# Vision tower block on one core: value store and placements ahead of a later image load in SyncE's loop

## The chip, the core and the metric

The kernel runs on one core of a Trainium2 chip. The metric is the device time of one launch in microseconds. The core has TensorE (PE: matrix products, with PEld its weight loads), VectorE (DVE), ScalarE (ACT), GpSimd (POOL) and SyncE (SP); SyncE only issues transfers here and waits on semaphores. A time is given as the median of the runs.

## What is computed

A patch embedding, one attention layer with twelve heads and one feed-forward layer with exact GELU, over 128 images of 16 patches and one class token, width 192:

```python
w = einsum('po,eco->ecp', pinv, proj_weight)            # patch weights resized
h = einsum('bcipjq,ecpq->bije', patches(x), w) + proj_bias
h = concatenate([cls_tok, h], axis=1)                   # 17 tokens an image
h = h + attention(layernorm(h))                         # 12 heads of 16
h = h + gelu(layernorm(h) @ in_weight.T + in_bias) @ out_weight
```

Everything is float32.

## The kernel before, in words

The 128 images are worked in G = 8 groups of 16 images: 256 patch tokens, TILES = 2 tiles of 128. Group i's attention is worked in round i of a loop that every engine writes out by hand; round i also projects group i + 1, embeds group i + 2 and finishes the feed-forward layer of group i - 1 and the second product of group i - 2. An engine keeps the order in which its instructions stand; semaphores join the engines.

Image tiles: `x_s` has XSLOTS = 3 slots of 768 KB. `load_x(g)` (L204 to L207) waits until the group that had the slot is embedded (`pe_embed`) and issues one transfer. Tiles 0, 1 and 2 are loaded at the start by SyncE, 3 and 4 by ScalarE, and 5, 6 and 7 by SyncE in its loop, rounds 0, 1 and 2.

Values: TensorE projects the values of a group, VectorE adds their bias into `v_tok` (`values`, L869, semaphore `dve_val`; in the trace `v_tok` is a part of `wt_s`). `place_v(g)` (L226 to L237) on SyncE waits for them and stores them in DRAM (L228, 192 KB). Then it waits until the products of the group before the last are done (`pe_pv`, for g of 2 and more) and the store has landed (`v_stored`), and issues twelve transfers of 16 KB (L235), one for each head. These lay the values out by heads in `vbd`, which has room for two groups. The landing of all twelve is `v_in`, on which TensorE waits ahead of the first product of attention weights and values of the group (`pv`, in the trace `a_ps<-vbd,pT`).

SyncE's loop (L253 to L261), round i: store the output of group i - 2 (L257) once VectorE has finished it, load image tile i + 5, place the values of group i + 1. All these transfers go through one hardware queue, that of SyncE. The values of group 0 are placed ahead of the loop.

TensorE in round 1: scores of group 1's first half, turns and output projection, transposes of the first half (`p_transposes`, L345), one projection (`project_group`), `pv` of the first half, scores of the second half, transposes of the context (`c_transposes`, L368), values of group 2 (`project_v`), turns of the second normalised tile (L302, L303), transposes of the second half, one projection, `pv` of the second half, and the first feed-forward product (`ffn1`). VectorE in round 1: maxima and differences of the scores (L831, L834), residual and statistics, the normalisation (L818), the context of the first half (L850), maxima of the second half. ScalarE: exponentials (L632), the copy of the context (L645, L646), the GELU (L685), whose table is loaded ahead of it.

Of the kernel before, what the change touches and what calls it, by code (L numbers as in the profile page):

```python
# [31 lines left out]
G = B // GB  # L32
# [18 lines left out]
def vit_tower(nc, xt, wt, pinvt, pbias, cls, wqkv, bqkv, bv, wout, bout, win, bin_, w2, ident, hmask, v_dram, vcls_dram,  # L51
              out_p, out_c):
    with ExitStack() as ctx:
# [148 lines left out]
        @block.sync  # L202
        def _(sp):
            def load_x(g):  # L204
                if g >= XSLOTS:
                    sp.wait_ge(pe_embed, TILES * (g - XSLOTS + 1))
                sp.dma_start(x_s[:, g % XSLOTS], xt[g]).then_inc(x_in[g % XSLOTS], 16)  # L207

            for k in range(OC):
                sp.dma_start(wt_s[:, k], wt[:, k]).then_inc(w_in[k], 16)  # L210
                sp.dma_start(pinv_s[:, k], pinvt[:, k]).then_inc(w_in[k], 16)  # L211
            def load_spread(rows):
                for r in rows:
                    sp.dma_start(spread[:, r, :], (cls, pbias, bout, bv)[r].partition_broadcast(P)
                                 ).then_inc(spread_in[r // 2], 16)

            load_x(0)
            sp.dma_start(wqkv_raw[:, 0], wqkv[:, 0]).then_inc(wqkv_in, 16)
            sp.dma_start(wqkv_raw[0:EB, 1], wqkv[0:EB, 1]).then_inc(wqkv_in, 16)
            sp.dma_start(wqkv_raw[EB:P, 1], wqkv[EB:P, 2]).then_inc(wqkv_in, 16)  # L220
            load_spread((0, 1))
            load_x(1)
            load_spread((2, 3))
            load_x(2)

            def place_v(g):  # L226
                sp.wait_ge(dve_val, g + 1)
                sp.dma_start(v_dram[g].rearrange("(t p) e -> p t e", p=P), v_tok).then_inc(v_stored, 16)  # L228
                if g >= 2:
                    sp.wait_ge(pe_pv, STEPS * (g - 1))  # L230
                sp.wait_ge(v_stored, 16 * (g + 1))
                for h in range(HH):
                    for hf in range(2):
                        at = hf * EH + h * DK
                        sp.dma_start(vbd[h * NT:h * NT + NP, g % 2, :, hf, h * DK:(h + 1) * DK],  # L235
                                     v_dram[g].rearrange("(b t) e -> t b e", t=NP)[:, :, at:at + DK]
                                     ).then_inc(v_in[g % 2], 16)  # L237

            sp.wait_ge(pe_fold, 4)
            sp.dma_start(win_raw[:, 0], win[:, 0]).then_inc(win_in, 16)  # L240
            sp.dma_start(win_raw[0:EB, 1], win[0:EB, 1]).then_inc(win_in, 16)
            sp.dma_start(win_raw[EB:P, 1], win[EB:P, 2]).then_inc(win_in, 16)

            sp.wait_ge(dve_cls_val, 1)
            sp.dma_start(vcls_dram, vcls[:]).then_inc(vcls_stored, 16)
            sp.wait_ge(pool_zero, 1)
            sp.wait_ge(vcls_stored, 16)
            for h in range(HH):

                sp.dma_start(vbd[h * NT + NP:h * NT + NT, :, :, :, h * DK:(h + 1) * DK].rearrange(  # L250
                    "p r b f d -> p (r b f) d"), vcls_dram.rearrange(
                        "i (f d) -> (i f) d", f=2)[:, h * DK:(h + 1) * DK].unsqueeze(0)).then_inc(vcls_in, 16)
            place_v(0)  # L253
            for i in range(G + 2):
                if i >= 2:
                    sp.wait_ge(dve_out, TILES * (i - 1))
                    sp.dma_start(out_p[i - 2], os_[:, i % 2]).then_inc(out_done[i % 2], 16)  # L257
                if i + 5 < G:
                    load_x(i + 5)
                if i + 1 < G:  # L260
                    place_v(i + 1)  # L261
            sp.wait_ge(dve_out, TILES * G + 1)
            sp.dma_start(out_c, osc[:]).then_inc(out_done[2], 16)
            sp.wait_ge(out_done[0], 16 * (G // 2))
            sp.wait_ge(out_done[1], 16 * (G // 2))
            sp.wait_ge(out_done[2], 16)
# [873 lines left out]
```

## Time and profile before

| | |
|---|---|
| median of 3 runs | 221.72 us |
| lowest, highest | 221.23, 223.18 us |
| the profiled execution | 223.42 us, span 221.6 us |
| TensorE busy | 207.9 us (94%) |
| VectorE, ScalarE, GpSimd busy | 151.3, 105.7, 33.9 us |
| moved by transfers | 17.52 MB, mean 79 GB/s |

The span runs from the first to the last instruction; all times in views count from its start in us. "Busy" of TensorE is from modelled ends of pipelined products. In the rows, `L235` is a line of the kernel, `a<-b` says what is written from what, `x12` how many instructions, and a bracket behind an entry gives the idle time ahead of it and what ended it.

### The profile page before, as it was taken

The page shows a single profiled execution, that of the slowest core. Times are in us where ns is not written, and L with a number is a line of the kernel's source. Part 1 is how long each engine was busy: PE and PEld are TensorE (multiplying, and loading weights), DVE is VectorE, ACT ScalarE, POOL GpSimd, SP SyncE. Part 2 cuts the span into 40 slices and gives each one's busy share as a digit, 9 for nine tenths or more (in the row PEclk, how much of TensorE's full clock was granted, in tenths as well). Part 3 has the DMA queues.
Part 4 walks back from the last instruction along what each step waited for, and adds up shares of the span by engine and source line. Part 5 has one row for each costly group of instructions (what it writes and reads, how often), then busy time and mean ns, then how long its engine had stood idle before and what let it go on. Part 6 is the DMA issues. An engine that isn't in the chain of part 4 may idle for free.

```text
span 221.6 us, 5668 instructions
## 1 busy us (share of the span) xinstructions
PE 207.9 (94%) x2267; PEld 190.0 (86%) x2267; DVE 151.3 (68%) x397; ACT 105.7 (48%) x236; POOL 33.9 (15%) x42
## 2 busy tenths in 40 slices
PE   7999899997779899999999999999999998889994
PEld 3777899895679799999999999999999898779894
DVE  1004388987858696969696969696968788576634
ACT  2002043342515940794079308931894596366470
POOL 9000169230103001300130013000300000101000
PEclk9999999999969999999999999999999999999999
DMA  6998671645432300622220122012200121010011
GB/s 170 350 371 263 221 255 29 183 50 170 45 132 46 29 34 5 182 25 50 47 27 0 37 50 26 1 40 50 24 3 36 38 26 12 0 40 0 0 40 53
DMA packets 35546, 17.52 MB, mean 79 GB/s; under 512 B 27840, under 2 KB 32832, under 8 KB 35520
## 3 DMA queue, kind: packets, MB, share of 16 engines
q1 hardware_dynamic: 34464, 14.77, 26.3%
q10 hardware_dynamic: 1056, 2.38, 3.2%
q8 instruction: 18, 0.29, 0.6%
q14 instruction: 8, 0.07, 0.1%
HBM read 13.88 MB, written 3.27 MB: 77 GB/s over the span
## 4 chain that ended last, share of the span: by engine, by line
PE 62%; DVE 10%; SPq 9%; DMA 8%; ACT 5%; issue 3%; POOL 1%; DVEq 0%; ACTq 0%
PE d L271 40%; PE v L271 7%; SPq L235 5%; PE a_ps L271 5%; PE s_ps L271 4%; DMA wqkv_raw<-wqkv 4%; DMA v_dram<-wt_s 3%; PE a_ps L368 2%; ACT pinv_s L685 2%; PE a_ps L345 2%; SPq L210 2%; SPq L211 2%; DMA vbd<-v_dram 1%; ACT gl_hi L689 1%; PE v L302 1%
## 5 line engine op out<-in xcount | busy, mean ns | idle before, releaser
L1064 POOL TENSOR_TENSOR rstd<-ve,mhalf 128x2 f32<-128x2 f32 (+1 forms) x18 | 12.6, 702 | 169.3 <-DVE ve L812 169.2
L271 PE MATMUL d<-xT,win_s 128*128 128x256 f32 x230 | 29.5, 284 | 1.3 <-DVE wt_s L927 0.8
L271 PEld LDWEIGHTS d<-xT,win_s 128*128 128x128 f32 x230 | 27.6, 188 | 2.6 <-issue 1.0
L919 DVE TENSOR_TENSOR gl_lo<-pinv_s,gl_hi 128x512 fp32r<-128x512 f32 (+1 forms) x26 | 17.6, 681 | 17.6 <-ACT gl_hi L689 17.6
L271 PE MATMUL d<-wf,x_s 128*128 128x192 f32 x156 | 28.0, 331 | 0.9 <-DVE wf L884 0.9
L271 PEld LDWEIGHTS d<-wf,x_s 128*128 128x128 f32 x156 | 25.0, 190 | 2.1 <-DVE wf L884 1.3
L632 ACT ACTIVATE pexp<-ssub 128x408 f32<-128x408 f32 x16 | 8.7, 544 | 37.3 <-DVE ssub L834 37.2
L271 PE MATMUL d<-w_s,gl_hi 128*128 128x384 f32 x90 | 21.2, 350 | 0.7 <-ACT gl_hi L689 0.7
L271 PE MATMUL d<-xT,wqkv_s 128*96 128x256 f32 (+1 forms) x150 | 21.6, 289 | 0.0
L860 DVE TENSOR_SCALAR kbd<-kT,mask_s 96x544 f32<-96x544 f32 x48 | 21.1, 507 | 0.0
L685 ACT ACTIVATE pinv_s<-d,bin_s 128x256 f32<-128x256 f32 x46 | 19.1, 466 | 2.4 <-PE d L271 2.2
L271 PEld LDWEIGHTS d<-xT,wqkv_s 128*96 128x96 f32 x150 | 18.2, 162 | 0.3 <-issue 0.2
L689 ACT ACTIVATE gl_hi<-pinv_s 128x512 fp32r<-128x512 f32 (+1 forms) x26 | 16.2, 623 | 0.8
L271 PEld LDWEIGHTS d<-w_s,gl_hi 128*128 128x128 f32 x90 | 15.2, 189 | 1.3 <-ACT gl_hi L689 1.0
L271 PE MATMUL s_ps<-kbd,qT 96*32 96x102 f32 x512 | 15.8, 262 | 0.3 <-ACT qT L649 0.3
L636 ACT ACTIVATE pT<-a_ps 102x512 f32<-102x512 f32 x15 | 8.9, 594 | 14.8 <-PE a_ps L345 14.8
L271 PE MATMUL a_ps<-vbd,pT 102*32 102x96 f32 x480 | 13.1, 249 | 2.9 <-DMA vbd<-v_dram 2.2
L271 PEld LDWEIGHTS a_ps<-vbd,pT 102*32 102x32 f32 x480 | 9.8, 109 | 5.9 <-issue 3.8
L271 PEld LDWEIGHTS s_ps<-kbd,qT 96*32 96x32 f32 x512 | 12.7, 112 | 1.8 <-issue 1.3
L879 DVE TENSOR_TENSOR wqkv_s<-wqkv_raw,wqkv_s 128x1152 fp32r<-128x1152 f32 x1 | 1.4, 1359 | 17.9 <-ACT wqkv_s L702 17.9
L271 PE MATMUL d<-w_s,gl_lo 128*128 128x192 f32 x90 | 12.2, 271 | 0.0
L271 PEld LDWEIGHTS d<-w_s,gl_lo 128*128 128x128 f32 x90 | 12.2, 190 | 0.0
(124 smaller groups left out, 381.7 us busy)
## 6 DMA issues: line engine op xcount, KB each, us to landing
x_s<-xt SPq DMA_DIRECT2D x6, 768.0 KB, 6.1
wt_s<-wt SPq DMA_DIRECT2D x8, 288.0 KB, 5.1
x_s<-xt ACTq DMA_DIRECT2D x2, 768.0 KB, 4.9
v_dram<-wt_s SPq DMA_DIRECT2D x8, 192.0 KB, 2.0
vbd<-v_dram SPq DMA_DIRECT2D x96, 16.0 KB, 2.0
out_p<-wt_s SPq DMA_DIRECT2D x8, 192.0 KB, 2.0
pinv_s<-pinvt SPq DMA_DIRECT2D x8, 128.0 KB, 5.5
wqkv_raw<-w ACTq DMA_DIRECT2D x1, 576.0 KB, 3.8
```

The source lines that it names most:

```text
L210: sp.dma_start(wt_s[:, k], wt[:, k]).then_inc(w_in[k], 16)
L211: sp.dma_start(pinv_s[:, k], pinvt[:, k]).then_inc(w_in[k], 16)
L235: sp.dma_start(vbd[h * NT:h * NT + NP, g % 2, :, hf, h * DK:(h + 1) * DK], v_dram[g].rearrange("(b t) e -> t b e", t=NP)[:, :, at:at + DK] ...
L271: return pe.matmul(out, lhsT, rhs, start=start, stop=stop)
L345: last = pe.transpose(attn_bank(s)[0:HK, (tl * 2 + hf) * P:(tl * 2 + hf + 1) * P], pexp[:, tl, hf * HK:(hf + 1) * HK], id_s[:, :])
L632: act.activation(pexp[:], ssub[:], ACT.Exp, scale=SCALE).then_inc(act_exp, 1)
L636: act.activation(pT[:, s % 2].rearrange("p a b q -> p (a b q)"), attn_bank(s)[0:HK, :], ACT.Copy).then_inc(act_pt, 1)
L685: last = act.activation(raw[:, m * w:(m + 1) * w], src[:, m * w:(m + 1) * w], ACT.Gelu, bias=bin_s[:, c:c + 1])
L689: act.activation(gl[0][:, chunks[0]:chunks[0] + k, cols], raw[:, 0:k * w].rearrange("p (c n) -> p c n", c=k), ACT.Copy).then_inc(act_gh, 1)
L860: ins = dve.tensor_scalar(kbd[:, :, :, h * NT:(h + 1) * NT].rearrange("p a b t -> p (a b) t"), kT[:].rearrange("p a (b t) -> p (a b) t", t ...
L919: dve.tensor_tensor(gl[1][:, at, cols], gl_raw[:, n % 2, 0:k * w].rearrange("p (c n) -> p c n", c=k), gl[0][:, at, cols].bitcast(F32), ALU ...
L1064: pool.tensor_tensor(rstd[:, ln, at:at + n], ve[:, ln, at:at + n], mhalf[:, 0:n], ALU.pow).then_inc(pool_rstd, 1)
```

## The change

In SyncE's loop the call that loads image tile i + 5 and the call that stores and places the values of group i + 1 change places:

```diff
                 if i >= 2:
                     sp.wait_ge(dve_out, TILES * (i - 1))
                     sp.dma_start(out_p[i - 2], os_[:, i % 2]).then_inc(out_done[i % 2], 16)
+                if i + 1 < G:
+                    place_v(i + 1)
                 if i + 5 < G:
                     load_x(i + 5)
-                if i + 1 < G:
-                    place_v(i + 1)
```

On SyncE at the end of round 0 of its loop (`-` is the order before, `+` the order now; `x_s<-xt` is an image tile, `v_dram<-wt_s` the store of values, `vbd<-v_dram` a placement; in brackets the semaphores waited for):

```order
 L235 DMA vbd<-v_dram 16x16x16 [waits v_stored]
 L235 DMA vbd<-v_dram 16x16x16 x11
-L207 DMA x_s<-xt 128x1536 [waits pe_embed]
 L228 DMA v_dram<-wt_s 128x2x192 [waits dve_val]
 L235 DMA vbd<-v_dram 16x16x16 [waits v_stored]
```

The load of tile 5, which stood between group 0's placements and group 1's store, is gone from there; the store now follows the placements directly.

On SyncE in rounds 1 and 2 of its loop:

```order
 L235 DMA vbd<-v_dram 16x16x16 [waits v_stored,pe_pv]
 L235 DMA vbd<-v_dram 16x16x16 x11
+L207 DMA x_s<-xt 128x1536 [waits pe_embed]
 L257 DMA out_p<-wt_s 128x384 [waits dve_out]
-L207 DMA x_s<-xt 128x1536 [waits pe_embed]
 L228 DMA v_dram<-wt_s 128x2x192 [waits dve_val]
 L235 DMA vbd<-v_dram 16x16x16 [waits v_stored,pe_pv]
 L235 DMA vbd<-v_dram 16x16x16 x11
+L207 DMA x_s<-xt 128x1536 [waits pe_embed]
```

Here tiles 6 and 7 move behind the placements of groups 2 and 3. No other engine's order changes.

## Rows read from the trace of the kernel before

**Rows 1.** The page, the span in 40 slices: TensorE's granted clock in tenths

```profile
PEclk9999999999969999999999999999999999999999
```

**Rows 2.** Chain that ended last, 39 to 68 us: start us, us, what

```profile
39.15 1.99 DMA v_dram<-wt_s
...
48.82 4.94 DMA v_dram<-wt_s
...
59.03 2.98 DMA vbd<-v_dram
...
62.15 0.94 PE a_ps L271 x32
63.09 1.36 PE s_ps L271 x32
64.45 1.02 PE a_ps L368 x4
65.47 1.51 PE d L271 x10
...
67.42 0.44 PE a_ps L345 x4
```

**Rows 3.** Timeline of SyncE's queue, 48 to 77 us: start us, us, instruction

```profile
48.33 0.45 SPq L207 DMA_DIRECT2D x_s<-xt  x1
...
53.77 5.71 SPq L235 DMA_DIRECT2D vbd<-v_dram  x12
59.53 0.45 SPq L207 DMA_DIRECT2D x_s<-xt  x1
...
69.67 6.74 SPq L235 DMA_DIRECT2D vbd<-v_dram  x12
```

**Rows 4.** DMA issues, 48 to 60 us, and whole span: KB each, us to landing

```profile
x_s<-xt SPq DMA_DIRECT2D x2, 768.0 KB, 4.9
...
v_dram<-wt_s SPq DMA_DIRECT2D x8, 192.0 KB, 2.0
```

**Rows 5.** Timeline of TensorE, 58 to 63 us

```profile
58.53 1.42 PE L271 MATMUL d<-xT,wqkv_s 128*96 128x256 f32 x10
62.15 0.94 PE L271 MATMUL a_ps<-vbd,pT 102*32 102x96 f32 x32 [2.20 <-DMA vbd<-v_dram]
```

**Rows 6.** Windows: us, PE, PEld, DVE, ACT, POOL busy, PEclk, DMA share, GB/s

```profile
62.15:67.42 5.27, 5.27 (x84) 4.95 (x85) 3.17 (x9) 0.88 (x3) 0.47 (x1) 0.68 0.26 104
...
63.00:64.00 1.00, 1.00 (x32) 1.00 (x28) 0.56 (x1) 0.00 (x0) 0.00 (x0) 0.50 0.53 197
...
194.00:196.00 2.00, 1.19 (x35) 1.01 (x36) 1.89 (x6) 1.26 (x1) 0.00 (x0) 1.00 0.00 0
```

**Rows 7.** Chain that ended last, 84 to 91 us, round 2

```profile
84.84 0.80 PE a_ps L271 x32
85.64 0.75 PE s_ps L271 x32
...
88.98 0.44 PE a_ps L368 x4
89.42 1.17 PE d L271 x10
```

**Rows 8.** Timeline of VectorE and ScalarE, 60 to 67 us

```profile
60.96 0.67 DVE L818 TENSOR_SCALAR xn<-h,mv,rstd 128x192 f32<-128x192 f32 x2
...
64.53 0.58 DVE L831 TENSOR_REDUCE smax<-s_ps 128x24 f32<-128x408 f32 x1 [0.83 <-PE s_ps L271]
...
66.47 0.17 ACT L646 ACTIVATE cTc<-a_ps 96x16 f32<-96x16 f32 x1
```

**Rows 9.** Chain that ended last: first use of image tile 5

```profile
104.90 1.97 PE d L271 x12
```

**Rows 10.** DMA queues, 62 to 64 us, then 76 to 78 us: instruction fetches

```profile
q8 instruction: 1, 0.02, 4.5%
...
q14 instruction: 1, 0.01, 1.7%
```

## The prediction

> **What bounds the kernel now.** I read five views, from the coarse one to the fine one.
>
> The slices of the page come first. TensorE's granted clock is at 9 in 39 of 40 slices; one slice shows 6 [rows 1]. It is the slice from 60.9 to 66.5 us, so something happens there and nowhere else.
>
> The chain of waits comes next [rows 2]. From about 62 us on it is nearly all TensorE until 169 us. Ahead of it, from 39.15 to 62.15 us, it runs through SyncE's queue and its transfers. The values of group 0 are stored (1.99 us to landing), then placed with twelve transfers of 16 KB. Then the store of group 1's values takes 4.94 us to land. Twelve more issues follow, and the last needs 2.98 us. TensorE's 32 products on `vbd` begin at 62.15.
>
> The timeline of SyncE tells what stands between [rows 3]. At 48.33 us image tile 5 is issued (768 KB), and at 48.82 the store of 192 KB behind it [rows 2]. SyncE waits for the store to land and issues its first placement at 53.77, its last at 59.03; tile 6 follows at 59.53. The issue table gives such an image load a median of 4.9 us and a store 2.0 us [rows 4]. So 4.94 us is the store's own 2 us plus some 3 us behind the image. In this trace a small transfer issued right behind a large one lands about when the large one does.
>
> The timeline of TensorE gives the price [rows 5]. Its work before the placed values ends at 58.53 + 1.42 = 59.95 us, and it then idles 2.20 us with the transfer as releaser. It is TensorE's longest wait on a transfer inside the loop.
>
> The windows come last [rows 6]. In the microsecond from 63, right after that idle time, the granted clock is 0.50, the lower level of 1.2 GHz. Over the 5.27 us from 62.15 to 67.42 its mean is 0.68, so it was low for 5.27 x (1 - 0.68) / 0.5 = 3.4 us, in which TensorE did 1.7 us less than at 2.4 GHz. It shows in the chain: its first four pieces take 0.94, 1.36, 1.02 and 1.51 us [rows 2], against 0.80, 0.75, 0.44 and 1.17 us for the same counts at 85 to 90 us [rows 7]. The difference is 1.67 us.
>
> **The change part by part.** No instruction is added or removed; three image loads (tiles 5, 6, 7) move behind the store and twelve placements of their round. Other engines have the same order.
>
> 1. Round 0, the store. It is now issued at 48.33 instead of 48.82. What stands ahead in the queue is only the last placement of group 0 (issued about 47.8), no longer 768 KB. The sum takes the 1.99 us of the store alone [rows 2]; the other end is the 4.94 us of the row where it stood behind an image. The first is nearer, since the large transfer is gone. It lands at 50.4.
>
> 2. Round 0, the placements. Twelve issues last 5.71 us, the last one starting 5.26 us after the first [rows 3], at about 55.6. I let it land after 2.98 us, as before with an image right behind it: 58.6. With the slower issues of the third set (6.74 us, rows 3) it is 59.7. If also this last transfer took 4.94 us, 61.6. TensorE needs it at 59.95, so by the two likelier sums the wait of 2.20 us is gone whole, by the worst one 1.6 us of it stays.
>
> 3. What is late next. The products then run at 59.95 to 60.75 and the scores until 61.50, at full clock. The four transposes behind them need VectorE's context, and VectorE is busy with the normalisation until 60.96 + 0.67 = 61.63 [rows 8]; before, it stood waiting for the products. Context (0.56) ends at 62.23. Transposes 0.44, project values 1.17, and four transposes of the normalised tile 0.44 [rows 2, 7] bring TensorE to about 64.3. The next transposes also need ScalarE. From VectorE's maximum at 64.53 to the end of ScalarE's copy at 66.47 + 0.17 was 2.11 us [rows 8]; begun at 62.27 it ends at 64.4. So they start at 64.4 instead of 67.42 [rows 2].
> The gain there is 67.42 - 64.4 = **3.0 us**: 2.2 of wait and 1.7 of slow clock, less some 0.8 in which TensorE now waits for VectorE, and handovers of 0.1.
>
> 4. Afterwards. From 67.42 on TensorE, ScalarE and VectorE release one another and nothing has a fixed time: the transposes at 67.42 are followed by a projection, products on `vbd` and the first feed-forward product, and ScalarE's GELU waits for that one. I carry the 3.0 us through whole. SyncE's stores of groups 2 and 3 follow VectorE's values and move with it.
>
> 5. The moved loads themselves. Tile 5 is issued at about 56.1, lands by 61, and is first read near 104.90 - 3 [rows 9]. Tile 6 was issued at 59.53 and goes now behind group 2's placements. These ran from 69.67 for 6.74 us [rows 3], so with the shift it goes at about 73.5. It is read one group after tile 5. Tile 7 goes, and is read, one round later still. Tile 5 has 40 us of cover, tile 6 more than 23, so they cost nothing; a tile without cover would cost the median of 4.9 us [rows 4]. The first out store still stands behind tile 6, as before, and nothing waits for an out store in these rounds.
>
> The page "DMA: Bandwidth & Descriptors" of the Trainium skill, Rules for kernel authors, advises to issue a transfer early and wait for it late. That speaks against moving the loads; here the row of their first use bears out that they keep their distance, and the early tile is what the urgent store stood behind.
>
> Sum: 223.42 - 3.0 = 220.4 us against the profiled execution (span 221.6 - 3.0 = 218.6). The median of the runs is 221.72, 1.7 below the profiled time, so the predicted time is 221.72 - 3.0 = 218.7 us.
>
> On the clock, the page "TensorE: Matmul & The Clock Gate" of the Trainium skill, Terms, prices a slow clock at the throttled time times (1 - K/N). With K/N of one half and the 3.4 us of the window row that is 1.7 us, and added whole to the wait it would make 3.9 us. The rows agree on TensorE's own loss, but VectorE's row above is why I take 0.8 less.
>
> **The rivals.**
>
> A. The wait goes and the clock part doesn't. Either the clock still falls somewhere in this group, or it did not fall in most of the runs behind the median, whose spread (221.23 to 223.18) is as large as its price. At full clock from 62.15, scores end at 63.70, transposes at 64.1, project values and turns at 65.8; ScalarE's copy ends near 65.9. Against 64.4 the gain is 1.5 us: 220.2 us. For it: TensorE is idle 0.8 us at 61.5 still. Against it: in the stretch from 194 us it is busy only 1.19 of 2 us, and the clock holds 1.00 [rows 6].
>
> B. VectorE or ScalarE is not late and all 3.9 us come back: 217.8 us. For it: waits of some tenths may be read wrongly. Against it: VectorE's order is fixed, and its normalisation has nothing to do with the products.
>
> C. The change does not bring the placement forward. The store's 4.94 us would then come from the twelve small transfers ahead of it, not from the tile. Placements start at 53.3, TensorE waits as before: gain 0.4 us, 221.3. Against it: the twelve carry 192 KB together, a quarter of the tile, and all but the last were issued over half a microsecond ahead of the store. No store of this trace stands right behind placements alone, so the median of 2.0 us over all eight [rows 4] doesn't settle it.
>
> D. Slower: an instruction fetch lands behind a moved image. One fetch falls at 76 to 78 us, in a stretch without images [rows 10]; 3 us earlier it lies inside tile 6's transfer (73.5 to 78.4). If the engine had less than 4.9 us of instructions in hand, it stops for what is lacking; with none, 4.9 - 3.0 = 1.9 us slower, 223.6. It decides once more than 3.0 us are lacking. Against it: fetches at 62 to 64 us ran beside tile 6's transfer [rows 10], and no engine there has an issue stop that the chain puts down to it.
>
> **How the numbers follow.** The forecast has a chance of 0.53, A 0.22, C 0.14, B 0.06, D 0.05. A measurement of this kernel tells about 1% from no change, 2.2 us. The forecast's gain lies within 2.2 to 3.5 us nearly always; I put 0.02 of it below the bound. Faster by over 1%: 0.51 + 0.06 = 0.57, and 0.02 for slow-clock runs in A with more than its price, 0.59. Within 1%: A, C and the rest, 0.37. Slower: 0.04 of D. The range goes from B (217.8, less 0.2) to past A towards C: 217.6 to 220.9, which leaves out C and D.
>
> **What would show it.** Right: the store of group 1 issued near 48.3 and landed in about 2 us; the first placement at 50.4, the last at 55.6; the products on `vbd` at about 60.0 with no transfer as releaser; VectorE's context directly behind its normalisation; TensorE's clock 9 in all slices; the later groups 3 us earlier at each step, tile 5's first use at about 101.9 among them. Wrong: a landing of 4 to 5 us for that store (C), a slow-clock slice near 60 us (A), an engine with an issue stop near 74 to 78 us (D), or an equal gain at 68 us that has shrunk at 105 us, which none of my steps contains.

## The result and the profile after

The changed kernel takes 220.65 us (median of 20 runs, 220.15 to 222.35), the kernel before 221.93 us beside it (20 runs, 221.23 to 225.89). The ratio is 0.9936, 95% interval 0.9918 to 0.9954. So the change gives some 1.3 us, less than half of the 3.0 us forecast. The time itself lies in the range, 1.95 above the forecast. The profiled execution took 220.99 us. The medians given here are of all runs; the ratios leave out runs that lie over 1.5% above the fastest of their kernel, so a ratio is not the quotient of two medians.

SyncE's queue in the changed kernel, 48 to 92 us, in order of time (start us, us, instruction), answers to [rows 3]:

```profile
48.98 0.45 SPq L228 DMA_DIRECT2D v_dram<-wt_s  x1
51.53 6.91 SPq L235 DMA_DIRECT2D vbd<-v_dram  x12
58.48 0.45 SPq L207 DMA_DIRECT2D x_s<-xt  x1
...
67.45 6.79 SPq L235 DMA_DIRECT2D vbd<-v_dram  x12
74.30 0.44 SPq L207 DMA_DIRECT2D x_s<-xt  x1
...
91.04 0.58 SPq L207 DMA_DIRECT2D x_s<-xt  x1
```

The store of group 1 is issued at 48.98 and the first placement follows at 51.53: 2.5 us, where it was 4.94 [rows 2]. The twelve issues took 6.91 us instead of 5.71, so a part of the lead is lost again, and the last one leaves SyncE at 58.4. That is still in time, as TensorE's timeline of the same kernel shows (answers to [rows 5]; in brackets idle time and releaser):

```profile
58.74 0.60 PE L345 MATMUL a_ps<-id_s,pexp 128*102 128x128 f32 x4
59.10 1.42 PE L271 MATMUL d<-xT,wqkv_s 128*96 128x256 f32 x10
60.44 0.87 PE L271 MATMUL a_ps<-vbd,pT 102*32 102x96 f32 x32
61.13 0.94 PE L271 MATMUL s_ps<-kbd,qT 96*32 96x102 f32 x32
62.72 0.64 PE L368 MATMUL a_ps<-id_s,wt_s 128*96 128x128 f32 x4 [0.65 <-DVE wt_s L850]
...
64.83 0.62 PE L345 MATMUL a_ps<-id_s,pexp 128*102 128x128 f32 x4
```

The products on `vbd` follow the projection with no wait. The next wait is the one named in step 3, 0.65 us for VectorE's context. VectorE had no gap ahead of it, as its timeline shows (answers to [rows 8]):

```profile
61.53 0.67 DVE L818 TENSOR_SCALAR xn<-h,mv,rstd 128x192 f32<-128x192 f32 x2
62.11 0.55 DVE L850 TENSOR_TENSOR wt_s<-a_ps,rinv 128x384 f32<-128x384 f32 x1
```

The stretch to compare is the one from the first half's transposes of round 1 to the second half's, two starts of `a_ps<-id_s,pexp`. It took 67.26 - 58.17 = 9.09 us in the first trace of before and takes 64.83 - 58.74 = 6.09 us now: 3.00 us, the sum of step 3. The whole span went from 221.6 to 219.2, 2.4 us only, because the round began 0.57 us later in this execution, at 58.74 instead of 58.17. That is not the change, which touches nothing before 48 us: the last placement of group 0, ahead of it in SyncE's order, was already issued some 0.7 us later. In a second trace of the changed kernel (a_again) the round began at 58.19, and the span was 218.6 us, 3.0 less than 221.6.

The page of the changed kernel has no slice with a slow clock (answers to [rows 1]):

```profile
PEclk9999999999999999999999999999999999999999
```

Profile against profile, then, the steps of the prediction came out. Median against median they did not. The experiments ask why.

### The profile page after: what moved, and what is told of

Its sections match the earlier page's. It is cut to its first block, busy times and chain, and to the rows that moved or that the text cites. A ratio compares the mean times of both kernels' runs of the same rounds, so it can differ in the third digit from the quotient of the medians.

```text
span 219.2 us, 5668 instructions
## 1 busy us (share of the span) xinstructions
PE 206.0 (94%) x2267; PEld 188.2 (86%) x2267; DVE 151.1 (69%) x397; ACT 105.6 (48%) x236; POOL 33.9 (15%) x42
## 4 chain that ended last, share of the span: by engine, by line
PE 68%; DVE 12%; ACT 7%; SPq 4%; DMA 4%; issue 3%; POOL 1%; ACTq 0%; DVEq 0%
PE d L271 43%; PE v L271 7%; PE a_ps L271 5%; PE s_ps L271 5%; DMA wqkv_raw<-wqkv 4%; PE a_ps L368 2%; ACT pinv_s L685 2%; PE a_ps L345 2%; SPq L211 2%; SPq L210 2%; DVE st L808 1%; DVE wt_s L850 1%; ACT gl_hi L689 1%; PE v L302 1%; DVE xT L826 1%
## 5 line engine op out<-in xcount | busy, mean ns | idle before, releaser
L271 PE MATMUL s_ps<-kbd,qT 96*32 96x102 f32 x512 | 15.1, 255 | 0.3 <-ACT qT L649 0.3
L271 PEld LDWEIGHTS s_ps<-kbd,qT 96*32 96x32 f32 x512 | 12.1, 109 | 1.8 <-issue 1.3
```

The costliest lines, as they stand in the source:

```text
L271: return pe.matmul(out, lhsT, rhs, start=start, stop=stop)
```

## The experiments

Theory 1: the first trace of before shows an unusual execution, with a longer wait and a slow clock that most executions do not have. Theory 2: the trace is usual, and the changed kernel gives part of the 3 us back elsewhere.

**b_again: the kernel before, unchanged.** No edit.

> The kernel before, unchanged, to read the clock of each of its runs. Theory 1 (the change removed the wait in every run, but the slow clock that my sum counted in full followed the wait only in some executions of the kernel before): most runs have a mean granted clock of 0.999 or more and lie at 221.2 to 222.1 us, the rest have 0.992 to 0.995 and lie 1.0 to 2.0 us higher. Theory 2 (the clock fell in nearly all runs, and the changed kernel gave some 1.7 us back elsewhere): most runs show 0.992 to 0.995, among them those near the median. Ratio 1.00 by either.

Measured: 221.36 us in 12 runs, ratio 1.0006 (0.9976 to 1.0036). Ten of the twelve had a mean granted clock of 0.998 or more and lay at 220.63 to 221.89 us; two had 0.990 and 0.991 and lay at 222.54 and 223.50. So theory 1: the slow clock is in few executions of before. By chance the profiled execution was again one of the few, and its windows show the clock at half speed behind the wait (columns as in [rows 6]):

```profile
61.00:62.00 1.00, 0.00 (x0) 0.00 (x0) 0.97 (x4) 0.47 (x2) 0.58 (x1) 1.00 0.68 86
...
65.00:66.00 1.00, 1.00 (x6) 1.00 (x6) 0.93 (x5) 0.85 (x3) 0.00 (x0) 0.50 0.00 0
```

**tile5_only: tile 5 alone moved.**

```diff
-                if i + 5 < G:
+                if 0 < i and i + 5 < G:
                     load_x(i + 5)
                 if i + 1 < G:
                     place_v(i + 1)
+                if i == 0:
+                    load_x(5)
```

> Only tile 5 goes behind the store and placements of group 1; tiles 6 and 7 keep their old places. Theory 1: the whole gain comes from this, ratio 0.993 to 0.995, store landed in about 2 us, no wait of TensorE on the placements of group 1. Rival (moving tiles 6 and 7 costs something that hides part of a larger gain of 3 us): 0.986 to 0.989.

Measured: 220.43 us against 221.26, ratio 0.9965 (0.9933 to 0.9996). The ratio lies a little above the band of theory 1, the interval covers it and leaves the rival out. One of the twelve runs took 293.79 us at a mean clock of 0.66; no trace shows what befell it. In its trace the store was issued at 48.39, the first placement at 50.47, and the stretch of round 1 took 6.10 us, as with the whole change.

**tiles67_only: tiles 6 and 7 alone moved.** The edit, against the changed kernel:

```diff
+                if i == 0:
+                    load_x(5)
                 if i + 1 < G:
                     place_v(i + 1)
-                if i + 5 < G:
+                if 0 < i and i + 5 < G:
                     load_x(i + 5)
```

> Tile 5 stays ahead of the store of group 1; only tiles 6 and 7 go behind the placements of groups 2 and 3. Theory (all of the gain comes from tile 5): ratio 0.999 to 1.002. Also, with tile 6 no longer issued right behind group 1's last placement, the last placement lands in 2.0 us instead of up to 3.0, so the long waits should be rarer. Rival (tile 6 delays the last placement and that is half of the gain): ratio 0.996 to 0.998.

Measured: 221.44 us against 221.55, ratio 1.0007 (0.9974 to 1.0039). It does nothing that these runs resolve. Its last placement landed in 1.95 us, as expected, but the same 2 us come with tile 6 in its old place too (1.98 us in b_again, 1.92 below), so long waits did not become rarer in a way that these runs resolve.

Its trace, of an execution of 224.97 us at a mean clock of 0.985, is the most telling one for the clock. Up to group 1's placements it has the order of before, and TensorE waited 1.77 us for them, with the slow clock behind. But the page shows a second stretch with a slow clock, far ahead of anything that the change touches; below it TensorE's timeline and a window there:

```profile
PEclk9999699999988999999999999999999999999999
...
23.27 5.85 PE L273 MATMUL d<-wf,x_s 128*128 128x192 f32 x24 [1.88 <-DVE wf L886]
...
24.00:25.00 1.00, 1.00 (x5) 1.00 (x4) 0.00 (x0) 0.00 (x0) 0.59 (x1) 0.50 1.02 301
```

These are the first products on the resized patch weights `wf`; TensorE waits for VectorE's copy of them in every kernel here. The first trace of before shows the same 24 products at full clock:

```profile
22.97 4.17 PE L271 MATMUL d<-wf,x_s 128*128 128x192 f32 x24 [0.89 <-DVE wf L884]
```

So one fall of the clock at 24 us cost 5.85 - 4.17 = 1.68 us, as much as the one behind the placements, and the round of interest began at 60.16 us. The mean clock of an execution does not tell the two places apart.

**filler: TensorE kept busy while it waits (12 products).** In round 1 of before, ahead of the products on `vbd`; nothing reads the result:

```diff
+                if i == 1:
+                    for _ in range(12):
+                        mm(v_ps[0][:, 0:E], id_s[:, :], wf[:, 0, 0, :], True, True)
                 pv(s0)
```

> The order of before, with 12 idle products of 128x128 by 128x192 (about 1.96 us together) on TensorE ahead of the products on vbd of group 1's first half; their result is read by nothing. TensorE is busy while it waits. Theory 1: the store still lands in 4.9 us and the products still start at about 62.2, but the clock stays 1.00 in every run, so the runs that lie high are gone: the profiled span is about 220.1, the median moves by 0 to 0.5 us (ratio 0.998 to 1.000). Theory 2 (the slow clock was in nearly every run of before): ratio 0.993, as good as the change. If the products on vbd start later than 62.3, the filler was too long.

Measured: 223.81 us, ratio 1.0116 (1.0090 to 1.0143). A miss of my own making: the 12 products appear as 24 matmuls and took from 59.92 to 63.92 us, twice what I had counted, so they themselves became the bound. No verdict on the clock.

**filler4: the same with 4 products.**

> The order of before, with 4 idle products ahead of the products on vbd of group 1 (12 of them took 3.95 us, so 4 take 1.3 us and end near 61.3 us); their result is read by nothing. Theory (two states of before: a wait of about 1 us in most executions, which does not lower the clock, and a wait of 1.7 us and more in a few, which does): all runs are at a clock of 0.997 or more, the median stays (ratio 0.998 to 1.001) and no run lies over 222.5 us on a chip where before has some over it. Rival (the high runs have another cause than TensorE's idle time): runs of 0.990 to 0.992 remain in about 1 of 7.

Measured: 221.62 us against 221.55, ratio 1.0007 (0.9973 to 1.0040). The median stays, as expected, but 3 of 12 runs had a clock of 0.992 and lay at 223.51 to 224.76 us. The rival holds here: TensorE's idle time at this place is not the only thing that the high runs hang on. The start of the program, as in the trace of tiles67_only, is a candidate; no trace shows one of these three runs. The trace of filler4, of an execution at a clock of 0.998, is useful all the same (TensorE's timeline; the four products appear as eight):

```profile
57.99 0.60 PE L345 MATMUL a_ps<-id_s,pexp 128*102 128x128 f32 x4
...
59.61 1.46 PE L271 MATMUL v<-wf,id_s 128*128 128x192 f32 x8
61.34 0.87 PE L271 MATMUL a_ps<-vbd,pT 102*32 102x96 f32 x32 [0.27 <-DMA vbd<-v_dram]
...
65.26 0.62 PE L345 MATMUL a_ps<-id_s,pexp 128*102 128x128 f32 x4 [0.20 <-ACT cTc L649]
```

With the order of before, the four idle products and no slow clock in this stretch, it took 7.27 us, not 9.09.

**b_look1 and b_look2: two more traces of before.**

> The kernel before once more, for one more trace. Two numbers are read: how long the last placement of group 1 takes to land (2.98 us in the first trace, 1.98 in the second), and the granted clock behind it. If the first trace was the unusual one: landing near 2.0 us, TensorE's wait 1.2 to 1.7 us, clock 1.00, and 7.0 to 7.4 us from the first half's transposes of round 1 to the second half's (9.1 in the first trace, 6.1 with the change). If it was the usual one: near 3.0 us and 9 us.

> The same as the look before it, for a further trace, with the same two readings.

Measured: 221.15 and 221.08 us, clocks 1.000 and 0.999. The chain of b_look1 (start us, us, what), against [rows 2]:

```profile
48.71 4.90 DMA v_dram<-wt_s
...
58.90 1.92 DMA vbd<-v_dram
60.81 0.14 issue
60.95 0.87 PE a_ps L271 x32
61.82 0.77 PE s_ps L271 x31
```

and TensorE's timeline in b_look1, and below it in b_look2:

```profile
57.95 0.60 PE L345 MATMUL a_ps<-id_s,pexp 128*102 128x128 f32 x4
58.30 1.42 PE L271 MATMUL d<-xT,wqkv_s 128*96 128x256 f32 x10
60.95 0.87 PE L271 MATMUL a_ps<-vbd,pT 102*32 102x96 f32 x32 [1.22 <-DMA vbd<-v_dram]
...
64.87 0.62 PE L345 MATMUL a_ps<-id_s,pexp 128*102 128x128 f32 x4 [0.20 <-ACT cTc L646]
```

```profile
58.27 0.60 PE L345 MATMUL a_ps<-id_s,pexp 128*102 128x128 f32 x4
...
61.00 0.87 PE L271 MATMUL a_ps<-vbd,pT 102*32 102x96 f32 x32 [0.94 <-DMA vbd<-v_dram]
...
64.92 0.62 PE L345 MATMUL a_ps<-id_s,pexp 128*102 128x128 f32 x4 [0.20 <-ACT cTc L646]
```

These are executions without a slow clock, as most are, though fast ones: on this chip the 11 runs of before at 0.999 and more lay at 221.14 to 223.29 us, with a median of 221.62. The store still takes 4.9 us behind the tile, but TensorE waits 1.22 and 0.94 us, the clock holds, and the stretch takes 6.92 and 6.65 us. The last placement landed in 1.92 and 2.56 us.

| trace | clock | TensorE's wait | the stretch of round 1 |
|---|---|---|---|
| before, first | 0.992 | 2.20 us | 9.09 us |
| b_again | 0.991 | 1.66 us | 8.62 us |
| tiles67_only (tile 5 as before) | 0.985 | 1.77 us | 8.69 us |
| b_look1 | 1.000 | 1.22 us | 6.92 us |
| b_look2 | 0.999 | 0.94 us | 6.65 us |
| changed | 0.999 | none | 6.09 us |
| a_again | 1.000 | none | 6.09 us |

**a_again: the changed kernel, on the chip of b_look1 and b_look2.**

> The changed kernel on the same chip as the two looks, to compare medians and clocks: theory (1.2 us from the wait in usual executions, and fewer executions with a slow clock) gives ratio 0.993 to 0.996, at most 1 run in 12 at a clock of 0.992 or less, where before has 1 in 6.

Measured: 220.41 us against 222.39, ratio 0.9944 (0.9909 to 0.9978). Two of 12 runs had a clock of 0.992, where I had allowed one; on this chip before had 6 of 17 at 0.992 or less.

**tile5_act: tile 5 from ScalarE's queue.** SyncE's loop starts with tile 6; in round 0 ScalarE issues tile 5 ahead of `qk_out(p, 0)`:

```diff
                     p_out(s0)
+                    load_x(5)
                     qk_out(p, 0)
```

> Tile 5 is loaded at nearly the same time as before (about 48 us), but from ScalarE's hardware queue; SyncE's queue has the order without it. Tells what made the store late. If it is the place in the queue (the store stands behind 768 KB in the same ring): the store lands in 2 to 3 us, TensorE does not wait, ratio 0.993 to 0.995. If it is that 16 DMA engines are shared and full: the store lands in 4 to 5 us and the ratio is 0.998 to 1.002.

Measured: 226.05 us, ratio 1.0185 (1.0139 to 1.0231); five of the six runs had a clock of 0.984 or less. The tile was issued at 46.97, the store on the other queue at 47.72:

```profile
40.55 7.12 SPq L235 DMA_DIRECT2D vbd<-v_dram  x12
47.72 0.45 SPq L228 DMA_DIRECT2D v_dram<-wt_s  x1
52.52 6.76 SPq L235 DMA_DIRECT2D vbd<-v_dram  x12
```

The store took 4.8 us in a queue where no tile stood ahead of it. So the place in SyncE's queue is not what delays it: a tile in flight in another queue does as much. Whether it held up the store itself or the last placement ahead of the store, or both, this run does not separate. It came out slower than either of my two cases, because the tile now also overtook the last placements of group 0. TensorE's timeline there:

```profile
52.39 0.87 PE L271 MATMUL a_ps<-vbd,pT 102*32 102x96 f32 x32 [2.44 <-issue]
53.18 0.65 PE L345 MATMUL v<-id_s,pexp 128*102 128x128 f32 x4
54.52 1.51 PE L271 MATMUL v<-vbd,pT 102*32 102x96 f32 x32 [0.69 <-ACT pT L636]
```

The view calls the 2.44 us ahead of group 0's products "issue". These products wait for ScalarE's copy, which ran at 46.96, and for group 0's placements. The view does not name the placements, but the list of transfers does: the last one of group 0, issued at about 47.2, took 5.1 us to land, until 52.3. In before these products start at 50.49 with no wait. The third entry shows the slow clock: the same count of products takes 1.51 us.

**between: tile 5 right behind the store.**

```diff
                 sp.dma_start(v_dram[g].rearrange("(t p) e -> p t e", p=P), v_tok).then_inc(v_stored, 16)
+                if g == 1:
+                    load_x(5)
...
-                if i + 5 < G:
+                if 0 < i and i + 5 < G:
                     load_x(i + 5)
```

> Tile 5 is issued right behind the store of group 1 and ahead of its placements. If only what is in flight while the store is underway matters: the store lands in about 2 to 2.5 us, and the placements start at about 51 and take 5.7 to 7.5 us with the tile in flight; the first of them land late, the last in 2 to 3 us; ratio 0.994 to 0.997, as with the change. If the tile, which shares the engines with the store, delays it as much from behind as from ahead: landing 4 to 5 us, ratio 0.998 to 1.002.

Measured: 220.49 us against 221.55, ratio 0.9947 (0.9918 to 0.9976), the stretch 6.09 us. SyncE's queue:

```profile
48.55 0.45 SPq L228 DMA_DIRECT2D v_dram<-wt_s  x1
49.05 0.47 SPq L207 DMA_DIRECT2D x_s<-xt  x1
50.77 6.66 SPq L237 DMA_DIRECT2D vbd<-v_dram  x12
```

The same half microsecond between tile and store, in the other order, and the store lands in 2.2 us. The placements behind the tile do land later at first (median 2.9 us up to 53 us), but their last one has no tile left ahead of it. Tiles 6 and 7 have their old places here. So one exchange, the store ahead of tile 5, brings what the change brings, as far as these intervals resolve it.

**two_tiles: the cost doubled.** Tiles 5 and 6 both ahead of the store.

```diff
-                if i + 5 < G:
-                    load_x(i + 5)
+                if i == 0:
+                    load_x(5)
+                    load_x(6)
+                if i == 2:
+                    load_x(7)
                 if i + 1 < G:
                     place_v(i + 1)
```

> The suspected cost doubled: tiles 5 and 6 both go ahead of the store of group 1. Tile 6 waits for the embedding of group 3, near 50.6 us, and 768 KB take about 4 us at 390 GB/s, so the store lands near 58 us, the last placement near 66 us: TensorE waits 5.5 to 6.5 us, the clock falls in nearly every run. By the theory (each tile ahead of the store costs its own transfer time): 5 to 7 us slower than before, ratio 1.022 to 1.032. If the store is not held up by tiles: within 1% of before.

Measured: 226.87 us against 222.39, ratio 1.0208 (1.0146 to 1.0270); TensorE waited 4.50 us, and the clock was 0.992 or less in all four runs. From SyncE's queue:

```profile
47.95 2.63 SPq L207 DMA_DIRECT2D x_s<-xt  x2
50.63 0.43 SPq L228 DMA_DIRECT2D v_dram<-wt_s  x1
56.64 5.77 SPq L235 DMA_DIRECT2D vbd<-v_dram  x12
```

The direction is right, the size 1 us too large in my sum: the store landed near 56.6, not near 58, and the ratio lies a little below the band that I gave. The clock fell at 61.7 us, still within the wait.

**vec_order: the changed kernel, VectorE's context first.** In round 1 context and the second half's maxima go ahead of the normalisation instead of behind it:

```diff
+                if i == 1:
+                    context(s0, summed)
+                    softmax_top(s1)
                 normalise(lambda t: h2[:, d % 2, t, :], xn2, 1, TILES, ("ln2", d)).then_inc(dve_xn2, 1)
                 if emb and i >= 2:
                     embedded(a, 0)
-                context(s0, summed)
-                if i in (1, G - 1):
+                if i > 1:
+                    context(s0, summed)
+                if i == G - 1:
                     softmax_top(s1)
```

> The changed kernel, and in round 1 VectorE computes the context of the first half and the maxima and differences of the second half ahead of the normalisation. It tests my step 3 (behind the products TensorE waits 0.65 us for VectorE). If that is what bounds the place: the wait goes, the second half's transposes start 0.4 to 0.6 us earlier, ratio to before 0.991 to 0.993 where the change alone has 0.994 to 0.9965 on this chip. Rival (ScalarE or the normalised tile's turns are late next): ratio as the change alone.

Measured: 220.19 us against 221.55, ratio 0.9926 (0.9898 to 0.9953), beside 0.9947 of between on the same chip. TensorE's wait for the context fell from 0.65 to 0.17 us:

```profile
62.05 0.64 PE L368 MATMUL a_ps<-id_s,wt_s 128*96 128x128 f32 x4 [0.17 <-DVE wt_s L850]
```

The stretch took 5.73 us, 0.36 less than the 6.09 of the change. VectorE did bound the place, by a little less than I wrote. It is the fastest kernel of this study, but its interval and those of the change and of between overlap, so the 0.3 us rests on one trace more than on the times.

## Why the prediction was wrong

*What bounds the kernel* held: the store behind the tile took 4.9 us in every trace of before. That it is the tile was right. That a store is late only behind a tile in its own queue would have been wrong (tile5_act).

*Steps 1 and 2* held: landing 2.5 us instead of the 1.99 taken, issues 6.91 instead of 5.71, and still no wait.

*Step 3* held as a mechanism, and its 3.0 us came out to the hundredth between the two profiles. That it agrees so closely is luck: 67.42 is a start in the chain, and the timeline has 67.26 for the same transposes, against which the sum would have been 2.9. It failed as a size for the median. Its two terms, 2.2 us of wait and 1.7 us of clock less 0.8, are those of one execution of before. In the two traces at full clock the wait was 0.94 and 1.22 us and the clock term nil, and the stretch lost 6.65 - 6.09 = 0.56 and 6.92 - 6.09 = 0.83 us. The executions themselves say how rare a slow clock is: of 87 executions of before whose clock is listed, 17 have 0.992 or less, with a median of 223.2 us, and 70 have 0.997 or more, with 221.39. Of 32 of the changed kernel 3 and 29, the 29 with a median of 220.51. At full clock the change is worth 221.39 - 220.51 = 0.88 us over several chips, which do not carry the two kernels in the same proportion. On the one chip with listed clocks of both, that of a_again, it is 221.62 - 220.37 = 1.25 us, from 11 and 10 runs.

*The last line of the sum* is the step that failed: it carried both terms of step 3 to an execution that has neither at that size. I took 3.0 us, worked out on an execution of 223.42 us, off a median of 221.72. The 1.7 us between the two stood in the table. They were the slow clock and the longer wait, so they could not be saved a second time from a median that did not have them. In their place the traces at full clock show a wait of 0.94 and 1.22 us, no clock term, and a gain of 0.56 and 0.83 us.

*Steps 4 and 5* held. In the changed kernel the second half's transposes at 64.83 are followed by a rest of 219.2 - 64.83 = 154.4 us; in the first trace of before it was 221.6 - 67.26 = 154.3. The first products on tile 5 moved from 104.73 to 102.32 us, by the 2.4 us of the span. Nothing was given back, and tiles 6 and 7 cost and gave nothing that the runs resolve (tiles67_only).

*The rivals.* A came, by the second of its two conditions: I gave it 0.22 and 1.5 us, and it was 1.3 by the medians. Its working still took the wait of 2.2 us as fixed, which is why it was too large by the traces. B, C and D did not come; the instruction fetches named in D stopped no engine that the rest of 154.4 us would show.

What stays open is the size: 0.6 to 0.8 us are shown by the traces, 0.88 and 1.25 by the executions at full clock, 1.3 by the medians on the first chip. The two traces of before at full clock are of executions at the fast end of theirs; perhaps the others wait longer for the placements, but no trace shows one. A rarer slow clock could give a part of the rest, but 3 of 32 against 17 of 87 is not clear of chance. The trace of tiles67_only shows how an execution can have a slow clock without this wait: it fell at 24 us as well, ahead of SyncE's loop. So some of the 17 may be such executions, and the 3 of the changed kernel, at 222.35 to 222.45 us, fit one such fall; none of them was caught in a trace. Why the first placement leads the end of TensorE's projection by 7.0 us in one trace of before (b_look2) and by 5.6 to 6.2 in the others of that order, and why the last lands in 1.9 to 3.0 us, was not tried.

## What to carry to other kernels

When the profiled execution is slower than the median, find out first which waits make the difference, and take them off the saving before it is carried to the median; further traces of the same kernel told it here, and the clocks of its single runs told it sooner. A small transfer that another engine waits for goes ahead of a bulk load that is needed 40 us later, and it is enough to pass it at the store itself. After such a wait is gone, look at the engine that is late next: here VectorE kept TensorE waiting for another 0.65 us.

## What was not expected of the hardware

The delay was as long from either queue. A store of 192 KB issued 0.49 us behind a tile of 768 KB in the same queue took 4.9 us, issued 0.75 us behind it from the other queue 4.8 us, and issued 0.5 us ahead of it 2.2 us. A tile is not the only thing that makes a store late: in the changed kernel the store of group 3, issued at 81.55 us with no tile issued since 74.30, took 3.7 us, and nothing here tells why.

The page "DMA: Bandwidth & Descriptors" of the Trainium skill, Issuing engines are not separate DMA queues, says that transfers issued by different engines run on the same 16 DMA engines and interleave there, and that issuing from several saves only issue time. The numbers above agree: the tile issued by ScalarE held up SyncE's transfers.

In round 1 TensorE's clock fell to 1.2 GHz behind waits for the placements of 1.66, 1.77 and 2.20 us, and within one of 4.50 us (two_tiles); it held at 2.4 GHz behind 0.94 and 1.22 us. At the start of the program it fell behind a wait of 1.88 us in tiles67_only and held behind 1.64 us in the changed kernel and 1.73 us in filler. The length of the wait alone thus does not tell: 1.66 us was too long at one place, 1.73 us was not at the other. Of whole executions, those of before with a slow clock lie some 1.8 us above the others (223.2 against 221.39, longer waits included), and those of the changed kernel 1.9 (222.42 against 220.51).
